# Scatters of the last group issued in a row, and eight padding stores moved to four earlier slots of the expert stage

## The diff under test

GpSimd no longer stores tiles 4 to 11 between the eight scatters of the last group, but after them. SyncE writes the eight paddings two at a time in slots 6, 7, 8 and 9, behind the load of each slot; before, it wrote one in each of the slots 8, 10, ... 22. The wait for the table moves from slot 8 to slot 6, and a condition on the slots falls away.

```diff
-assert AHEAD % XG == 0 and 8 + 2 * NE <= AHEAD - XG and P * AHEAD + NE * (P - 1) <= TOPK * B * P * (T // P - 2)
+assert AHEAD % XG == 0 and P * AHEAD + NE * (P - 1) <= TOPK * B * P * (T // P - 2)
@@ body
                 tp.do("pool", f"scatter{g}", ["slot", "weight", "x3_again"], lambda: nc.gpsimd.indirect_dma_start(
                     out=rows, out_offset=bass.IndirectOffsetOnAxis(sent[:, g:g + 1], 0),
                     in_=x3_rows[:, g // B, g % B, :], in_offset=None), line="scat", apart=(g == 0))
-                slot(4 + g, "pool")
@@ experts
             for j in range(4, NTILE):
-                tiles.slot(j, ("sp", "pe", "act", "dve", "y", "pool")[:5 if j < 4 + TOPK * B else 6])
+                tiles.slot(j, ("sp", "pe", "act", "dve", "y", "pool"))
                 if j > 4:
                     next(table_parts, None)
                     next(table_parts, None)
-                if me == "sp" and j in range(8, 8 + 2 * NE, 2):
-                    if j == 8:
+                if me == "sp" and j in (6, 7, 8, 9):
+                    if j == 6:
                         e.wait_ge(s_tab, 1)
-                    g = j // 2 - 4
-                    r = e.value_load(table[0:1, 2 * LATER + g:2 * LATER + g + 1], min_val=0, max_val=NE * REGION - P)
-                    e.dma_start(rows[bass.ds(r, P), :], a["padding"][g * P:(g + 1) * P, :]).then_inc(s_pad, 16)
+                    for g in range(2 * j - 12, 2 * j - 10):
+                        r = e.value_load(table[0:1, 2 * LATER + g:2 * LATER + g + 1], min_val=0,
+                                         max_val=NE * REGION - P)
+                        e.dma_start(rows[bass.ds(r, P), :], a["padding"][g * P:(g + 1) * P, :]).then_inc(s_pad, 16)
```

## The program it belongs to

```python
gate_logits = jnp.einsum('bpd,de->bpe', x, W_gate)
top_w, top_idx = jax.lax.top_k(gate_logits, K)          # K = 2 of E = 8
top_w = jax.nn.softmax(top_w, axis=-1)
combine = jnp.einsum('bpke,bpk->bpe', jax.nn.one_hot(top_idx, E, dtype=x.dtype), top_w)
out = jnp.zeros_like(x)
for e in range(E):
    h = jax.nn.gelu(jnp.einsum('bpd,dm->bpm', x, W_in[e]) + b_in[e], approximate=False)
    y = jnp.einsum('bpm,md->bpd', h, W_out[e]) + b_out[e]
    out = out + combine[..., e, None] * y
...
x = _layernorm(x + ...)
```

## Where the time went without the edit

| what | value |
|---|---|
| median of 3 runs | 1368.17 us (1363.71 to 1369.12) |
| the profiled execution's own time | 1363.71 us |
| its span | 1362.0 us |
| TensorE matmuls, busy | 1230.0 us (90%) |
| VectorE busy | 931.7 us (68%) |
| ScalarE busy | 647.0 us (48%) |
| GpSimd busy | 475.0 us (35%) |
| mean granted TensorE clock | 0.966 |

### Its profile

How to read it: one execution, slowest core, us unless ns; L and a number is a source line. 1 busy time by engine, 2 the same in 40 slices (tenths; PEclk the granted TensorE clock), 3 DMA queues, 4 the chain that set the end, 5 groups by cost and what they waited for, 6 DMA issues and landing times. The chain is left out here.

```text
span 1362.0 us, 44683 instructions
## 1 busy us (share of the span) xinstructions
PE 1230.0 (90%) x16735; PEld 753.9 (55%) x16735; DVE 931.7 (68%) x1967; ACT 647.0 (48%) x1330; POOL 475.0 (35%) x516
## 2 busy tenths in 40 slices
PE   7689999999999996999999999999999996799990
PEld 4244444444444442356556465656657463699990
DVE  5667888877887772257585867667585856675664
ACT  4256667666667666242332424242241422166664
POOL 7302211121111122015261535436162534466455
PEclk8789999999999999999999999999999998899995
DMA  6452111222111211331130304031130305023225
GB/s 201 129 196 63 51 47 50 58 52 64 49 46 50 63 30 48 104 86 23 42 81 22 99 15 106 0 84 38 33 95 0 94 2 161 21 60 98 74 59 192
DMA packets 80834, 94.74 MB, mean 70 GB/s; under 512 B 15744, under 2 KB 62848, under 8 KB 80560
## 3 DMA queue, kind: packets, MB, share of 16 engines
q1 hardware_dynamic: 74064, 78.51, 21.1%
q0 software_dynamic: 5472, 12.07, 3.0%
q10 hardware_dynamic: 1152, 2.10, 0.4%
HBM read 49.76 MB, written 22.56 MB: 53 GB/s over the span
## 5 line engine op out<-in xcount | busy, mean ns | idle before, releaser
L1710 DVE TENSOR_REDUCE arena<-banks 128x4 f32<-128x512 f32 (+3 forms) x336 | 343.7, 1067 | 92.6 <-PE banks L1479 88.1
L1645 ACT ACTIVATE arena<-banks 128x512 f32<-128x512 f32 x576 | 304.8, 605 | 163.7 <-PE banks L1479 158.6
L1479 PE MATMUL banks<-arena 99*32 99x512 bf16 (+7 forms) x6144 | 337.2, 331 | 29.8 <-DVE arena L1710 11.4
L1479 PEld LDWEIGHTS banks<-arena 96*32 96x32 bf16 (+1 forms) x6144 | 150.5, 97 | 192.1 <-ACT arena L1645 69.3
L479 PE MATMUL banks<-arena,h 128*128 128x512 f32 x512 | 226.7, 593 | 2.4 <-DVEq L405 1.0
L1846 POOL TENSOR_SCALAR_AFFINE_SELECT arena<-arena 128x512 f32<-128x512 f32 x128 | 79.6, 635 | 380.7 <-ACT arena L1645 367.2
L1546 PE MATMUL banks<-arena 128*32 128x512 f32 (+3 forms) x1536 | 153.3, 489 | 11.1 <-POOL arena L1846 10.9
L479 PEld LDWEIGHTS banks<-arena,h 128*128 128x128 f32 x512 | 94.7, 190 | 110.0 <-issue 104.5
L644 ACT ACTIVATE arena<-banks,sh 128x512 f32<-128x512 f32 x64 | 44.0, 687 | 218.4 <-PE banks L479 218.4
L683 POOL TENSOR_TENSOR arena<-arena,qdec 128x512 f32<-128x512 f32 x64 | 87.7, 1392 | 68.1 <-DVE arena L587 47.8
L1041 ACT ACTIVATE arena<-banks,b_in 128x128 f32<-128x128 f32 x284 | 81.1, 368 | 51.3 <-PE banks L1023 51.2
(11 more groups left out here) (191 smaller groups left out, 1742.1 us busy)
## 6 DMA issues: line engine op xcount, KB each, us to landing
arena<-arena SPq DMA_DIRECT2D x160, 128.0 KB, 2.7
arena<-k_parts SPq DMA_DIRECT2D x96, 96.0 KB
arena<-rows SPq DMA_DIRECT2D x71, 65.0 KB, 1.9
arena<-q_parts SPq DMA_DIRECT2D x64, 64.0 KB
k_parts<-arena SPq DMA_DIRECT2D x24, 128.0 KB, 3.2
q_parts<-arena POOLq DMA_DIRECT2D x24, 128.0 KB, 3.1
arena<-q_parts SPq DMA_DIRECT2D x32, 96.0 KB
arena<-in_xT SPq DMA_DIRECT2D x8, 256.0 KB, 4.5
```

Of the source, the lines that this page charges most:

```text
L1479: ins = nc.tensor.matmul(dst[c:c + 32, :], lhs[:, c:c + 32], rhs, start=start, stop=stop, skip_group_check=True)
L1645: nc.scalar.activation(pe_[:, s % NSLOT, :], score[s % NBANK], ACT.Exp, scale=SCALE0)\
L1710: nc.vector.tensor_reduce(mx[:, 1 if k0 else 0, qt, hs[0]:hs[-1] + 1], src, AX.X, ALU.max)\
```

## Measured

The edit cost 0.74% of the run time.

The kernel takes 1375.98 us (median of 5 runs, 1375.23 to 1380.16) against 1368.17 us before (median of 5, 1363.71 to 1369.86): slower by 7.8 us. The ratio of the two kernels is taken over more executions of the changed one, eighteen with a median of 1377.5 us (1374.73 to 1381.82), and is therefore a little larger: 1.0074, 95% interval 1.0055 to 1.0093, which is 10 us (7.5 to 12.7). The profiled execution has a span of 1375.8 us against 1362.0. Of these 13.8 us, 4.4 lie ahead of the change: the first scatter of the last group starts at 1211.35 instead of 1206.98, a difference between two executions of the same code. From the first scatter to the last tile's store it is 133.36 us (1211.35 to 1344.71) against 124.58 us (1206.98 to 1331.56): 8.8 us, the part that belongs to the change; the last 0.6 us lie behind that store.

What follows compares the result with a forecast made beforehand. The prediction took TensorE, at 1.90 us per tile in the expert stage, as the limit. Tile 22's 7.4 us delay, which holds tile 16's 1.6, plus perhaps half a microsecond of queueing gave 1368.17 + 8 = 1376.0 us, range 1370 to 1381.

Steps and rivals of the forecast that it cites:

- the forecast's terms, 7.4 and 0.5 us: Tile 22 lands 7.4 us after its turn was due, tile 16's delay included; queueing behind paddings adds perhaps half a microsecond.
- First: In the expert stage TensorE is the limit, one 128-row tile every 1.90 us, and can win back nothing it loses.
- Second: Eight scatters in a row on GpSimd put tile 4's store near 1217.5; tile 16 is there at 1222.1, 1.6 us late.
- Third: On SyncE a padding costs about 1.29 us; four slots of 3.7 us put tile 22's load at 1237.4, landed 7.4 us late.
- Fourth: Loads queueing behind the paddings add perhaps half a microsecond.
- Fifth: Strongest way to no slowdown: neighbouring paddings issue in about half the time, register reads overlapping; 1.6 us nearly all lost, time 1370.
- Last: The paddings' earlier end gains nothing, since no wait of TensorE hangs on them.

## Afterwards

### Why the prediction was right, and where its terms were off

The forecast was 1376.0 us, slower by 8; measured were 1375.98 us, slower by 7.8. That the two medians agree to 0.02 us is luck. The median of all eighteen executions of the changed kernel is 1377.5 us, and the stretch that belongs to the change, from the last group's first scatter to the last tile's store, grew by 8.8 us, while the forecast's terms, 7.4 and 0.5 us, come to 7.9.

Times of the changed kernel below are given less 4.37 us, by which that first scatter came later in its profiled execution (1211.35 against 1206.98).

**Main cause.** SyncE issues the loads of tiles in order, and two padding stores ahead of each of four loads (tiles 19 to 22) made each slot of its queue 3.7 to 4.3 us long, where TensorE uses a tile every 1.90 us. The scatters issued in a row had just taken away the lead that would have hidden this. TensorE, which was busy for the whole of the 42 us around it, then waited for a load at the turns (transposes) of five tiles, 16 and 19 to 22, for 7.8 us in all.

**What each part does.** Each was run alone. With the paddings moved alone the kernel was slower by 0.22% (interval 0.08 to 0.35%) and lost 2.0 us between the turns of tiles 15 and 23; with the scatters moved alone it lost 1.4 us there, and its whole time could not be told from the kernel's before. Together they lost 8.8 us there, far more than 3.4. The reason is slack. The four slots with paddings took 15.25 us with the paddings moved alone and 16.04 with both moves, where TensorE needs 7.72 for four tiles: 7.5 and 8.3 us lost against its pace. With the stores of tiles alternating with the scatters, tile 18's load is landed 5.5 us early and pays most of that; with the scatters in a row it goes 5.85 us later (1222.77 against 1216.92, both counted so that the first scatters fall together), lands 0.35 us late, and nothing is paid: 8.3 + 0.35 = 8.7 us.

**Step by step.** First, TensorE as the limit, with nothing to win back: right; after the last delayed turn it goes on at 1.90 us a tile to the end. Second, the scatters in a row put the store of tile 4 near 1217.5 and make its buffer's next tile, 16, 1.6 us late. The store came at 1217.22, and that load went 3.34 us behind it, not 2.6, since the store took 3.19 us to land where 2.3 had been assumed; the turn lost 1.95 us. Third, a padding costs 1.29 us of SyncE's queue, so four slots of 3.7 us put tile 22's load at 1237.4. Later paddings cost just 1.30, but the four slots took 16.04 us and not 14.8: the first two slots were 4.28 and 4.33 us long, with a first padding issue and a load issue (0.96 us instead of 0.35) that ran longer. Tile 22's load went at 1238.81 and its turn was 8.7 us late, not 7.4. Why those two slots were longer stays open. The first was longer in the other kernels too: 4.14 us with the paddings moved alone, and 3.82 against 3.3 to 3.4 with reads in place of the paddings, so its length does not all come from the stores. The load issue of 0.96 us was seen only in the one profiled execution of the changed kernel; with the paddings moved alone the load there issued in 0.35.

Fourth, a half microsecond was added for transfers queueing behind the paddings. That step failed: tile 22's load landed in 1.93 us right behind two paddings, and with the paddings gone from these slots and register reads in their place the waits came all the same. The half microsecond stood in for the longer first slots, so the total came nearer than its terms, by luck. Fifth, the forecast named as its strongest opposite that two neighbouring paddings issue in half the time, their register reads overlapping. They do not overlap: within a pair each read follows the other's store, and the two stores start 1.3 us apart. Last, it said that the paddings' earlier end gains nothing; before the change TensorE was busy for the whole of the 42 us in which it reaches tile 36, the first whose load waits for the paddings, and with the pairs in slots 14 to 20 the time, 1369.57 us, was no different from that with the scatters alone, 1369.92.

**Issue or transfer.** The Trainium skill, page "Perfetto Trace Analysis", section "DMA Instruction — HWDGE (DVE, Sync)", says that the profiled span of such a DMA is the sequencer's wait for the descriptor generator, its use and the sequencer's own semaphore increments, and that the data's movement is not in it. This case's trace agrees: a load's issue spans 0.35 us, its landing comes 1.93 us after the issue's start. For the cause only the first mattered, together with the read of the address ahead of it: with four register reads per slot and no paddings (2.2 us of queue instead of 2.61) TensorE again lost 6.3 us between those turns, and 2.2 of the 2.5 us by which this is less are the time that the four slots were shorter (13.88 us instead of 16.04). The same page, section "DMA Optimizations", says that balancing DMAs over the engines that can issue them may help where descriptor generation is the bottleneck; no run here shows what that would give, and here moving the stores to slots with slack was enough.

### What to carry to other kernels

Where a saturated engine is fed by an in-order queue, keep a ledger for each transfer: when it lands, when it is wanted, and what each extra instruction ahead of it costs in issue time, reads of registers included (here 1.3 us for a store at an address from a table). Two delays of the same chain do not add up: the first eats the slack, and the second is then paid in full (2.0 and 1.4 us alone, 8.8 together). Put work that nobody waits for into slots where the ledger shows slack; the same eight stores, begun eight slots later, cost nothing visible.

### What was not expected of the hardware

The address costs as much as the transfer's issue or more: from the start of a register's read to the start of the DMA that uses it 0.72 us pass, with 0.28 us for the read itself, 0.15 us for the address's arithmetic and the rest in short steps and gaps, against 0.35 us to issue a load into SBUF and 0.53 us to issue a store from DRAM to DRAM of the same 65 KB. Four reads with nothing behind them took 0.55 us each. The first padding was slower to issue than later ones: 0.64 us where 0.53 is usual, and 0.65 us both in the kernel before, where it stands alone, and with the paddings moved alone. In the changed kernel the load behind the first pair took 0.96 us instead of 0.35; with the paddings moved alone it did not.
